# A transformer block and a linear-attention block on one core: another order of the first stage, three maximum units in each of pair 0's first double steps, and other places for some work of the last head pair and of the last linear

**Profiler page.** One profiled execution on the slowest core, in us unless ns is written; L12 is line 12 of the kernel. 1 busy time (PEld: TensorE's weight loads), 2 busy tenths in 40 slices (PEclk: granted clock), 3 DMA queues, 4 the chain that ended last, 5 costly groups with the idle time before them and its releaser, 6 DMA issues.

```text
span 1089.5 us, 17478 instructions
## 1 busy us (share of the span) xinstructions
PE 1054.6 (97%) x6572; PEld 687.2 (63%) x6572; DVE 733.3 (67%) x1165; ACT 731.8 (67%) x864; POOL 666.1 (61%) x365
## 2 busy tenths in 40 slices
PE   8899999999999998999999999999999999989997
PEld 7665555555655553788886655555655555458986
DVE  4655576666666687976886466675756667687677
ACT  3257787777777788384255777787777777855434
POOL 2059888979788998100103888988879797911000
PEclk9999999999999999999999999999999999999999
DMA  5100210001101001201002120001000001020101
GB/s 169 40 30 20 69 30 31 20 30 33 42 34 31 30 21 59 88 1 49 20 1 88 49 68 30 30 21 30 30 30 20 30 26 34 20 82 6 40 1 39
DMA packets 29951, 41.52 MB, mean 38 GB/s; under 512 B 4102, under 2 KB 22956, under 8 KB 29868
## 3 DMA queue, kind: packets, MB, share of 16 engines
q1 hardware_dynamic: 29836, 40.39, 11.3%
q10 hardware_dynamic: 32, 0.01, 0.0%
HBM read 38.16 MB, written 2.23 MB: 37 GB/s over the span
## 4 chain that ended last, share of the span: by engine, by line
PE 85%; DVE 8%; ACT 3%; issue 2%; DMA 1%; POOL 0%; ACTq 0%; SPq 0%; DVEq 0%
PE ps L1476 19%; PE ps L1436 18%; PE ps L1455 15%; PE ps L1408 9%; PE ps L1489 9%; PE ps L1416 4%; PE ps L1600 4%; PE ps L1465 2%; DVE mpart L841 2%; DVE acc L983 1%; PE ps L1641 1%; PE ps L1387 1%; DVE rec L800 1%; ACT xT L1176 1%; ACT pb L1262 1%
## 5 line engine op out<-in xcount | busy, mean ns | idle before, releaser
L697 POOL TENSOR_TENSOR acc<-acc,pb 128x1024 f32<-128x1024 f32 x176 | 421.6, 2395 | 68.4 <-ACT pb L1262 52.2
L841 DVE TENSOR_REDUCE mpart<-ps 128x1 f32<-128x512 f32 x512 | 328.3, 684 | 188.8 <-PE ps L1436 187.7
L1262 ACT ACTIVATE pb<-ps 128x1024 f32<-128x1024 f32 x256 | 261.9, 1023 | 131.8 <-PE ps L1455 130.6
L1223 ACT COPY ps<-mb 128x1024 f32<-128x1024 f32 x256 | 260.3, 1017 | 28.0 <-DMA mb<-negative_rows 3.9
L1476 PE MATMUL ps<-pb,vn 128*64 128x512 f32 x1024 | 247.5, 605 | 0.6 <-ACT o_raw L1236 0.6
L1436 PE MATMUL ps<-pt 64*128 64x512 f32 x1536 | 234.7, 410 | 6.8 <-DVE mpart L841 5.4
L1436 PEld LDWEIGHTS ps<-pt 64*128 64x128 f32 x1536 | 135.7, 185 | 125.1 <-issue 95.1
L1455 PE MATMUL ps<-pt 64*128 64x512 f32 x1536 | 202.5, 393 | 8.5 <-ACT ps L1223 8.4
L1455 PEld LDWEIGHTS ps<-pt 64*128 64x128 f32 x1536 | 145.4, 185 | 51.9 <-ACT ps L1223 19.3
L549 POOL TENSOR_TENSOR rstd<-veps,nhalf 128x4 f32<-128x4 f32 x16 | 18.1, 1132 | 204.2 <-DVE veps L772 204.1
L1476 PEld LDWEIGHTS ps<-pb,vn 128*64 128x64 f32 x1024 | 62.4, 136 | 114.7 <-issue 76.7
(11 more groups left out here) (172 smaller groups left out, 1561.7 us busy)
## 6 DMA issues: line engine op xcount, KB each, us to landing
mb<-negative_rows SPq DMA_DIRECT2D x32, 512.0 KB, 3.7
wraw<-in_L_cond_W_qkv_dram SPq DMA_DIRECT2D x32, 128.0 KB, 2.4
wvraw<-in_L_cond_W_qkv_dram SPq DMA_DIRECT2D x16, 128.0 KB, 3.7
negative_rows<-negT SPq DMA_DIRECT2D x128, 1.0 KB
Wof<-in_L_cond_W_out_dram SPq DMA_DIRECT2D x2, 1024.0 KB, 6.0
W1s<-in_L_cond_W_dram SPq DMA_DIRECT2D x2, 1024.0 KB, 5.0
W2s<-in_L_cond_W_dram SPq DMA_DIRECT2D x2, 1024.0 KB, 7.6
xs<-in_x_dram SPq DMA_DIRECT2D x4, 256.0 KB, 5.6
```

What stands on the lines that cost most here:

```text
L697: g_.tensor_tensor(acc[:, c, :, :], other, pb[:, s % 4, :, :], ALU.add).then_inc(presum_done, 1)
L841: v.tensor_reduce(mpart[:, h * TPC + t, kc:kc + 1], ring[bank], AX.X, ALU.max).then_inc(ring_free[bank], 1)
L1223: a.copy(st[S % 2], mb[:, S // TT % NC, :, :]).then_inc(fill_done, 1)
L1262: a.activation(pb[:, s % 4, :, :], st[s % 2], ACT.Exp, scale=DH ** -0.5).then_inc(exp_done, 1)
```

**Starting point.**

- time, median of 3 runs: 1090.7 us (1090.65 to 1090.96)
- time of the profiled execution: 1091.48 us
- its span in the profile: 1089.5 us
- granted TensorE clock, mean: 0.997 of full speed
- TensorE (PE) busy: 1054.6 us, 97%
- VectorE (DVE) busy: 733.3 us, 67%
- ScalarE (ACT) busy: 731.8 us, 67%
- GpSimd (POOL) busy: 666.1 us, 61%
- chain that ended last: PE 85%, DVE 8%, ACT 3%, issue 2%, DMA 1%

**Computes.**

```python
mod = silu(c) @ W_mod + b_mod
sh_msa, sc_msa, g_msa, sh_mlp, sc_mlp, g_mlp = split(mod, 6)
x = x + g_msa * attention(modulate(layernorm(x), sh_msa, sc_msa))   # softmax(q k^T / 8) v, then @ W_out + b_out
x = x + g_mlp * (gelu(modulate(layernorm(x), sh_mlp, sc_mlp) @ W1 + b1) @ W2 + b2)
# second block
q = softmax(xn @ Wq + bq, -1); k = softmax(xn @ Wk + bk, 1); v = xn @ Wv + bv     # xn = layer_norm(x)
y = einsum(q, einsum(k, v))
h = layer_norm(y) * (1 + scale) + shift          # scale, shift = split(silu(emb) @ emb_W + emb_b)
x = x + gate * (silu(h) @ out_W + out_b)
```

**Patch.** Five things are changed. In the first stage the eight units of chunk 0 stand in a row, each followed by one column of the modulation, and the four value products stand behind them, between the units of chunk 1. Pair 0 has two more units of its own than the other pairs have; before, both lay in its first double step (four units, then two), and now the first two double steps have three each. In the last pair the copy of the output of the pair before goes from ScalarE to VectorE, behind the units of that double step. Also in the last pair GpSimd's remainder of pair 5 waits for VectorE's addition 7. In the last linear, the products of a half of the rows go by halves of the contraction (all four tiles with the first, then with the second), and the transposes of the second half of the rows come after four tiles instead of three. In the value products and the last linear only the first product into a bank now carries the start flag.

```diff
--- before.py
+++ after.py
@@ -53,10 +53,8 @@
 STAT_STEPS = (4, 6)
 LEAD_STEP = 6
 VECTOR_ADDS = (6, 7) + tuple(range(TT + 1, STEPS))
-NORM_STEP = 8
 SPLIT_V_STEPS = (4, 2)
 SPLIT_STEPS = (9, 7)
-LN3_BEFORE = 3
 LN1_AFTER = 3
 
 
@@ -68,12 +66,12 @@
 OWN_UNITS = [("max", 1, n) for n in range(5, 8)]
 NEXT_UNITS = [("max", 0, n) for n in range(8)] + [("max", 1, n) for n in range(5)]
 
-PROLOGUE = [("proj", 0), ("proj", 1), ("proj", 3), ("max", 0, 0), ("max", 0, 1), ("proj", 2), ("max", 0, 2), ("v", 0),
-            ("max", 0, 3), ("max", 0, 4), ("v", 1), ("max", 0, 5), ("v", 2), ("max", 0, 6), ("max", 0, 7), ("v", 3),
-            ("max", 1, 0), ("max", 1, 1), ("max", 1, 2)]
+PROLOGUE = [("proj", 0), ("proj", 1), ("proj", 3), ("max", 0, 0), ("max", 0, 1), ("proj", 2), ("max", 0, 2), ("max", 0, 3),
+            ("max", 0, 4), ("max", 0, 5), ("max", 0, 6), ("max", 0, 7), ("v", 0), ("max", 1, 0), ("v", 1), ("max", 1, 1),
+            ("v", 2), ("max", 1, 2), ("v", 3)]
 
 EARLY_GATES = 6
-COLUMNS_AFTER = [("v", 0), ("max", 0, 3), ("max", 0, 4), ("v", 1), ("max", 0, 5), ("v", 2), ("max", 0, 6), ("max", 0, 7)]
+COLUMNS_AFTER = [("max", 0, n) for n in range(8)]
 COLUMNS = (6, 7, 8, 9, 12, 13, 14, 15)
 
 
@@ -93,8 +91,8 @@
         own = [(p, u) for u in NEXT_UNITS[11:]] + own
     units = own + ([(p + 1, u) for u in NEXT_UNITS] if p < PAIRS - 1 else [])
     extra = len(own) - len(OWN_UNITS)
-    first = 2 * d + (extra if d else 0)
-    return units[first:first + 1], units[first + 1:2 * d + 2 + extra]
+    first, last = 2 * d + min(d, extra), 2 * d + 2 + min(d + 1, extra)
+    return units[first:first + 1], units[first + 1:last]
 
 
 def products_beside(p, d):
@@ -649,6 +647,8 @@
                         if s == 0 and 1 < p < PAIRS - 1:
                             attention_rest(b, p - 2)
                         if last and s == 8:
+
+                            wait_addition(pool, b, p, TT - 1)
                             attention_rest(b, PAIRS - 3)
                         if last and s == 9:
 
@@ -814,6 +814,13 @@
                 dve.wait_ge(o_free, g2 + 1 + 1)
                 v.tensor_tensor(OT[:, bass.ds(p, 1), c * CH:(c + 1) * CH].rearrange("p o n -> p (o n)"), o_raw[:, :], rec[:, :],
                                 ALU.mult).then_inc(norm_done, 1)
+
+            def take_output(b, p, c):
+
+                g = b * PAIRS + p
+                dve.wait_ge(pv_done, g * STEPS + (c + 1) * TT + PV_CREDIT)
+                dve.wait_ge(norm_done, g * 2 + c + 1)
+                v.tensor_copy(o_raw[:, :], o_ps).then_inc(o_free, 1)
 
             def projection(b, p, par, item, use):
 
@@ -946,9 +953,9 @@
             norm_rest(0, 1)
             for item in PROLOGUE:
                 beside_item(0, item)
-                if item == ("max", 0, 5):
+                if item == ("max", 1, 0):
                     gate_rows(0)
-                if item == ("max", 0, 6):
+                if item == ("max", 1, 1):
                     gate_rows(1)
             modulation()
 
@@ -990,6 +997,8 @@
                             for to, item in units:
                                 maxima(b, to, item, RING[b, to, item])
                         if last:
+                            if d == 1:
+                                take_output(b, p - 1, 1)
                             if d == 2:
                                 over_sums(b, p - 1, 1)
                             if d == 3:
@@ -1272,7 +1281,7 @@
                             take_sums(b, p - 1, 1)
                         if not last and d == 6:
                             take_sums(b, p, 0)
-                        if d == 1 and p > 0:
+                        if d == 1 and 0 < p < PAIRS - 1:
                             take_output(b, p - 1, 1)
                         if d == 5:
                             take_output(b, p, 0)
@@ -1413,7 +1422,8 @@
                         n = 0
                         for kin in range(KD):
                             for w, xx in ((wvh, xnh), (wvh, xnl), (wvl, xnh)):
-                                last = mm(ring[bank][:, t * 2 * P:(t + 1) * 2 * P], xx[:, kin, ts], w[:, kin, :], start=(n == 0), stop=(n == 5))
+                                last = mm(ring[bank][:, t * 2 * P:(t + 1) * 2 * P], xx[:, kin, ts], w[:, kin, :],
+                                          start=(t == 0 and n == 0), stop=(n == 5), skip_group_check=True)
                                 n += 1
                 last.then_inc(ring_full[bank], 1)
 
@@ -1487,9 +1497,22 @@
                         pe.wait_ge(ol_last, ready)
                     for lhs, rhs in terms:
                         i = mm(y_ps(j0, t), lhs[:, k, t * P:(t + 1) * P], rhs[:, k, :],
-                               start=(k == 0 and lhs is terms[0][0] and rhs is terms[0][1] and (j0 < 16 or t < 4)),
-                               stop=(k == n - 1 and lhs is terms[-1][0]), skip_group_check=j0 == 16)
+                               start=(k == 0 and lhs is terms[0][0] and rhs is terms[0][1]),
+                               stop=(k == n - 1 and lhs is terms[-1][0]))
                 i.then_inc(y_full, 1)
+
+            def linear_output(b, h):
+
+
+                for k in range(KD):
+                    pe.wait_ge(lnT_done, ln_seq(b, 3) * 4 + 2 * h + k + 1)
+                    for t in range(h * TPC, (h + 1) * TPC):
+                        if k == 0:
+                            pe.wait_ge(resid_done, b * 24 + 16 + t + 1)
+                        i = mm(y_ps(16, t), xT[:, k, t * P:(t + 1) * P], oW[:, k, :], start=(k == 0 and h == 0),
+                               stop=(k == KD - 1), skip_group_check=True)
+                        if k == KD - 1:
+                            i.then_inc(y_full, 1)
 
             def of_parts(xh_, xl_, wh_, wl_):
 
@@ -1699,13 +1722,9 @@
                 pe.wait_ge(ya_done, b * 8 + 8 + 2)
                 pe.wait_ge(ow_done, b + 1)
                 beside(LATE_VALUES[2])
-                pe.wait_ge(lnT_done, ln_seq(b, 3) * 4 + 2)
-                for t in range(TT):
-                    if t == LN3_BEFORE:
-                        layer_norm(b, 3, 1)
-                    if t == TPC:
-                        pe.wait_ge(lnT_done, ln_seq(b, 3) * 4 + 4)
-                    product(b, 16, t, ((xT, oW),), KD)
+                linear_output(b, 0)
+                layer_norm(b, 3, 1)
+                linear_output(b, 1)
 
                 pe.wait_ge(resid_done, (b + 1) * 24 + 4 - 2)
 
```

**After the run.** The kernel needs nearly the same time, 0.35% less.

The changed kernel takes 1086.57 us (median of 10 runs, 1083.97 to 1088.77), the kernel before 1090.48 us (10 runs, 1088.41 to 1091.80); the ratio is 0.9965, with an interval of 0.9951 to 0.9978, so it is faster by 2.4 to 5.3 us, 3.8 us in the middle.

A forecast was written before the change was run, and what follows sets the result against it. TensorE is busy for 97% of the span, so only its waits and the order around them can give time back. Terms: 2.5 + 1.2 + 0.8 + 1.0 = 5.5 us, thus 1085.2 us, range 1081.5 to 1088.9.

The forecast's parts named there:

- Start: Ahead of the first scores: value products moved behind let the negated maxima leave up to 4.6 us earlier; gain 2.5 us.
- First double steps: Units behind the first scores: two in a row wait less for VectorE's reductions than three; gain 1.2 us for both batches.
- Last pair: VectorE's additions 6 and 7 take half, ending TensorE's wait; output copy delays a value product 2.3 us; net gain 0.8 us.
- Tail: Last linear products begin on the first half of their input, overlapping ScalarE's second half; 0.5 us per batch, 1.0 us.
- The forecast's way to a slower kernel: Output copy delays ScalarE's fills by 2.3 us in both batches, eight units stall on VectorE; about 1093 us.

**Why the time fell as forecast, and which steps of the forecast failed.**

The main cause is in the last pair: GpSimd's remainder no longer runs beside VectorE's two additions. Beside it they took 5.37 us together and TensorE waited 2.0 us in each batch for the row sums' input; with only this part of the change put into the kernel before, they took 2.54 us, the waits were gone, and the time fell from 1090.37 to 1086.68 us (ratio 0.9961, 0.9947 to 0.9975), as much as the whole change gives (0.9965, 0.9951 to 0.9978). The Trainium skill says (SBUF — State Buffer, section "SBUF: two separate sides") that a VectorE instruction with two SBUF inputs and a GpSimd instruction that reads SBUF hold one pair of ports in turn, each for its whole length. The trace agrees: in the kernel before each of the four additions took 1.9 to 3.4 us and ended 1.1 us after the end of the GpSimd instruction beside it, as if it had started only about there; alone an addition takes 1.27 us. Behind TensorE's wait the clock can fall as well: in three traces of kernels with GpSimd running beside the additions it fell at three of the six waits, for another 0.8 to 1.5 us, and in four traces of kernels with GpSimd held back it did not fall there. The rest of the change gains at the start and loses on the output copy.

Point by point:

- **Start, forecast 2.5 us: the mechanism was right, the size was wrong.** The maxima do leave early: from the first maximum unit to their transpose it was 18.96 us and is 14.47, 4.5 us less (up to 4.6 was forecast). But the first scores come only 0.57 us earlier by the same measure. The term that was mis-sized is what ScalarE keeps: the forecast allowed "a little" for the last value copy and the fill. Between these two stands the first activation by Exp, with a table load of 1.28 us. In the kernel before it lay in ScalarE's wait for the maxima and cost nothing; once the maxima came early, it was what the fill waited for. With only that activation moved ahead of the value copies, the changed kernel took 1083.01 us instead of 1086.57. Its trace shows 2.6 us of this: the first scores came 1.33 us earlier after the first unit, and the stretch behind them was 1.29 us shorter, as the clock no longer fell there. Even then TensorE waited 0.98 us for the last value copy and the fill, so these keep about 1.0 us of a wait of 2.67 us, where the forecast had allowed about 0.2.
- **First double steps, forecast 1.2 us for both batches: the size was near, the reason was wrong.** The forecast took it from fewer waits for VectorE's reductions. Behind the first scores there are as many as before (0.87 and 0.85 us beside 0.88 and 0.85). The stretch is 1.49 us shorter because the clock falls once instead of twice: in the kernel before it went down to 0.50 again at 59 to 63 us, behind two such waits, so that a unit took 1.52 us instead of 0.96, and the twelve products behind it 3.9 us instead of 2.9. The Trainium skill (TensorE: Matmul & The Clock Gate, section "HAM oscillation — how this bites in real kernels") describes the half rate coming back where the wait is longer than the burst of matmuls before it; the trace differs, as the waits of 0.88 and 0.85 us here were shorter than the unit of 0.96 us between them. What keeps the second fall away is, as far as the traces show, the three and three units: with four and then two the fall came in four of six such stretches (three kernels, two batches each), with three and three in none of eight. With only the three and three units in the kernel before, the stretch took 15.26 us (16.85 before) and the time fell by 1.9 us (ratio 0.9983, 0.9970 to 0.9995). With only the new order it took 15.31 us in batch 0, but batch 1 of the same trace had the fall; so that the order helps here is not shown. Batch 1 shows no gain between the two profiles (14.02 and 14.06 us), since the kernel before happened to have no fall there; with the fall, as in two other traces with four units and then two, it takes 15.53 us.
- **Last pair, forecast 0.8 us net: both effects were right, the net was too small.** It is 2.0 us. The forecast saw the additions at half their time and the value product late by 2.3 us (2.2 measured), but charged the late product with most of that. Holding GpSimd back shortens the last pair by 2.2 us in each batch (30.88 and 30.83 to 28.68 and 28.67 us), and the copy behind VectorE's transpose gives 1.2 us back, about half of its wait. With the copy put back on ScalarE the changed kernel took 1083.48 us and its last pair 28.7 us: as placed, the copy is a loss.
- **Tail, forecast 1.0 us: this step failed.** In batch 0 the stretch from the transposes ahead of the last linear to the next batch's first unit grew by 0.19 us, in batch 1, to the end, it shrank by 0.31. The forecast took its gain from the run of 3.73 us, but TensorE waited only 0.24 us ahead of that run. Starting on the first half of the input saves 0.67 us of a wait in batch 1 (1.30 to 0.63). In batch 0 TensorE had no wait there to save, as value products of the next batch stand ahead of it. And the transposes of the second half of the rows now stand behind four tiles instead of three, so that the wait for ScalarE's next output is 0.43 us in both batches instead of 0.24. The parts of the tail weren't run alone; this is read from the two traces.
- **The forecast's way to a slower kernel**, not taken, had the output copy cost its full delay while the row of eight units stalls on VectorE. The copy cost half of its delay, and the eight units did not stall: between each two of them stands a column, and TensorE begins one every 1.43 us, while VectorE takes 1.3 us for two reductions.

Summed, the forecast had 5.5 us and the traces show 4.15; that the two are near is in part luck, as errors of both signs cancel: the start and the tail were too high by 1.9 and 0.9 us, the double steps and the last pair too low by 0.3 and 1.2 us. What the first stage's new order is worth by itself stays open: alone in the kernel before it brought the first scores forward by 0.6 us (26.30 to 25.71), and the time did not move (ratio 1.0001, 0.9988 to 1.0014), an interval too wide to show so little.

**What to carry to other kernels.**

When an order is changed so that one input comes earlier, list everything else that the waiting instruction's engine does just before it, things that were hidden in the old wait above all: a table load of 1.28 us took most of a gain here, and moving it was worth about as much as the change. Where two engines slow each other down, holding back the one with slack can be worth more than moving work between them; and before work is moved to an engine with more idle time, look at what stands ahead of it in that engine's order.

**What the runs showed of the hardware.**

- TensorE's granted clock fell to 0.50 (1.2 GHz) behind a wait of 2.3 to 2.7 us (six traces) and stayed at 1.00 behind one of 0.98 us at the same place (one trace). Behind two waits of 0.8 to 0.9 us with one unit of 0.96 us between them it fell in four of six stretches, though the instructions were the same: at 580 to 590 us the mean was 0.83 with the new order alone and 1.00 in the kernel before. With more work between the two waits it fell in none of eight. Behind a single wait of 1.9 to 2.0 us in the last pair it fell three times out of six.
- One such fall costs 0.8 to 1.5 us, and it makes stretches of a trace differ where no instruction has changed.
- At the very start, sixteen small products took 3.41 us in four of the seven traces and 1.84 us in the other three, at a granted clock of 1.00 in all seven; the first maximum unit begins some 2 to 3 us later in the four. The profiles don't show why.
